# First graph layer: in the odd batch of a pair, three of the seven cells fetched by indirect DMA instead of two

### What does this kernel compute?

```python
def spmm(edge_row, edge_col, edge_val, m):
    gathered = edge_val[:, None] * m[edge_col]
    return jax.ops.segment_sum(gathered, edge_row, num_segments=N_NODES)
h = spmm(src, dst, edge_weight, x @ W1)
h = jax.nn.relu(h)
out = spmm(src, dst, edge_weight, h @ W2)
x = _layernorm(x + out, axis=-1)
```

### What was edited?

In the second (odd) batch of each pair, three cells instead of two take their rows by indirect DMA, and four instead of five by matmuls. In the even batch it stays at two and five.

```diff
-JQ = (2, 2)
+JQ = (2, 3)
 JP = (SJ - JQ[0], SJ - JQ[1])
 QA = (0, JQ[0])
 QP = JQ[0] + JQ[1]
```

### What did one profiled run look like?

The page is one execution under the profiler, slowest core; times in us unless marked ns, Lnnn a source line. Parts: engine busy times, 40 slices in busy tenths (PEclk is TensorE's granted clock), DMA queues, the critical chain, the costliest instruction groups (busy, mean ns, idle before and its releaser), DMA issues. The chain is left out here.

```text
span 13505.0 us, 273288 instructions
## 1 busy us (share of the span) xinstructions
PE 8341.1 (62%) x86757; PEld 7333.9 (54%) x86793; DVE 6297.6 (47%) x23205; ACT 2543.3 (19%) x7197; POOL 5954.0 (44%) x6063
## 2 busy tenths in 40 slices
PE   5877777777777777732222234777773455555555
PEld 5867777776777777422222233666662344444443
DVE  8964444444444444521111125555555455555556
ACT  3531111112111111300000001111111222232323
POOL 4633333332333333056666651555551555555552
PEclk8888888888888888865555566888886555565565
DMA  1013333333333333521111113222222111111113
GB/s 49 26 46 87 87 87 85 87 87 102 87 87 87 87 85 87 182 66 46 46 45 46 46 51 98 79 78 78 78 80 66 38 39 39 39 39 39 39 39 60
DMA packets 814543, 917.55 MB, mean 68 GB/s; under 512 B 134629, under 2 KB 709837, under 8 KB 814093
## 3 DMA queue, kind: packets, MB, share of 16 engines
q1 hardware_dynamic: 630566, 527.69, 13.5%
q0 software_dynamic: 183424, 382.54, 11.9%
q10 hardware_dynamic: 487, 6.55, 0.1%
HBM read 788.24 MB, written 134.42 MB: 68 GB/s over the span
## 5 line engine op out<-in xcount | busy, mean ns | idle before, releaser
L1191 PE MATMUL psum<-ring 128*128 128x128 bf16 x23640 | 2055.3, 257 | 1010.9 <-issue 931.0
L1191 PEld LDWEIGHTS psum<-ring 128*128 128x128 bf16 x23640 | 1852.7, 119 | 1214.8 <-issue 1163.3
L477 POOL DMA_INDIRECT ring<-att_table,idx x1592 | 1549.4, 973 | 1319.8 <-ACT idx L464 724.2
L477 POOL DMA_INDIRECT ring<-rel_table,idx x1568 | 1489.5, 950 | 782.7 <-issue 462.5
L544 PE MATMUL psum<-sel,ring 128*128 128x128 f32 x3136 | 654.9, 398 | 1642.6 <-DVE sel L513 1148.9
L1128 DVE TENSOR_SCALAR ring<-sel,iota_col 128x640 bf16<-128x640 bf16 x1576 | 536.4, 383 | 2252.1 <-PE psum L1191 2215.4
L544 PEld LDWEIGHTS psum<-sel,ring 128*128 128x128 f32 x3136 | 620.2, 305 | 1677.9 <-DVE sel L513 1173.4
L1135 DVE TENSOR_SCALAR state<-iota_row,state 128x128 f32<-128x128 f32 x5488 | 1495.2, 362 | 0.0
L1114 POOL DMA_INDIRECT ring<-gcn_table,idx x784 | 742.8, 948 | 1482.6 <-PE psum L1191 1257.4
L1114 POOL DMA_INDIRECT ring<-rows,idx x784 | 743.0, 948 | 1474.7 <-PE psum L1191 1249.8
L1381 POOL DMA_INDIRECT state<-hyp_table,state x980 | 948.0, 967 | 878.9 <-ACT state L1466 560.9
(11 more groups left out here) (406 smaller groups left out, 14137.2 us busy)
## 6 DMA issues: line engine op xcount, KB each, us to landing
ring<-xparts SPq DMA_DIRECT2D x987, 192.0 KB
sel<-drow SPq DMA_DIRECT2D x788, 160.0 KB
rel_table<-tout SPq DMA_DIRECT2D x98, 512.0 KB, 2.6
ring<-srow SPq DMA_DIRECT2D x199, 192.0 KB
ring<-att_table,idx POOLq DMA_INDIRECT x1592
ring<-rows SPq DMA_DIRECT2D x56, 448.0 KB
ring<-rel_table,idx POOLq DMA_INDIRECT x1568
xparts<-state SPq DMA_DIRECT2D x28, 672.0 KB, 3.6
```

The lines of the kernel that those rows point to most:

```text
L477: pool.indirect_dma_start(out=ring[:, u, k, 0:width], out_offset=None, in_=table, in_offset=bass.IndirectOffsetOnAxis(ap=idx[:, u, k:k + 1 ...
L1191: last = nc.tensor.matmul(rowsP[v][:, j * P:(j + 1) * P], reach[v][:, t, j * P:(j + 1) * P], xwin[u][:, t, i, :], start=(t + i == 0), stop ...
```

### What were the times without the change?

| | us |
|---|---|
| median of 3 runs | 13517.04 (13513.74 to 13540.29) |
| the profiled execution's own time | 13506.83 |
| its span | 13505.0 |
| TensorE matmuls busy, all stages | 8341.1 |
| GpSimd busy, all stages | 5954.0 |
| L1206 matmuls, both groups of rows | 1059.2 + 503.6 |

### What did the forecast say?

TensorE was taken to bound both passes, with idle gaps during indirect DMAs. A gap 1.25 us longer less 0.49 us of matmuls gave +0.76 us a pair, +298 us over 392 pairs: 13815, stated as 13800 us, range 13310 to 14120.

### Did it help?

Slower: a run takes 3.8% more time than it did.

The changed kernel took 14051.49 us (median of 8 runs, 14038.33 to 14064.01), the kernel before 13528.38 us on the same chip (8 runs): ratio 1.0385, 95% interval 1.0373 to 1.0396. It is slower by 523 us, 1.33 us in each of the 392 pairs. The profiled execution took 14018.57 us, its span is 14016.8 us, against 13505.0 before.

The account below looks back on a forecast made before the run.

Parts of the forecast that it names:

- TensorE sets the pace, but stands idle 2.4 us a pair while the pair's indirect DMAs are under way: Both passes: other engines wait for TensorE's gathers; its gather matmuls idle 931.0 us unexplained, 2.4 us in each of 392 pairs.
- It ends with the last of them: Gather after each scatter: the remaining matmuls follow about 1 us after the pair's last indirect DMA was issued.
- The prediction's rival: Gap comes from window loads or instructions between scatter and gather; fifth DMA hides, 192 us saved, 13325 us; faster 0.40.
- TensorE is short of instructions: Gap after each scatter: TensorE lacks instructions while indirect DMAs are under way, doing nothing for a whole microsecond.
- Six matmuls fewer save 0.49 us a pair: Gather: 6 of 60 matmuls a pair removed, 0.35 us at full clock or 0.63 at half, 0.49 taken.
- The gap grows by 1.25 us: Gap after the scatter: a fifth indirect DMA, 1.25 us after the fourth, lengthens it if it ends with the last.
- The clock can add to this: TensorE's clock fell from 1.00 to 0.50 in one pair's gap of two, gather then 2.7 us longer; may reach most pairs.
- the upper end of the range: Whole kernel: 14120 us, if a longer gap brings the clock's fall to most pairs.
- The sum without it: Whole kernel: net +0.76 us a pair, times 392 is +298 us, giving 13815 us, without the clock's fall.
- the two effects that the sum had: Each pair: six gather matmuls removed, 0.49 us saved, and a gap 1.25 us longer; net +0.76 us.

### Why was the prediction right, and where its sum fell short?

The main cause: the fifth indirect DMA of a pair keeps TensorE starved of matmuls for longer, and the longer starvation drops its clock to 1.2 GHz in nearly every pair. The starved stretch, from TensorE's first pause after a pair's first indirect DMA to the end of the last such pause, grew from 3.22 to 4.71 us (medians), and pairs with over 1 us at that clock from 61% to 98%. Added alone to the kernel before, with its result unused, that DMA made the kernel slower by a factor of 1.0689, while leaving out six gather matmuls a pair alone gave 0.9875; the change has both and came to 1.0385. One DMA fewer than before gave 0.9457, although it costs six matmuls more. (Ratios are to the kernel before on the same chip; the change ran on one chip, the other runs on a second.)

- *TensorE sets the pace, but stands idle 2.4 us a pair while the pair's indirect DMAs are under way.* Right. The idle time follows them: with the DMAs issued a gather earlier, it moved out of the gather matmuls (0.3 us unexplained in all) into the scatter's (919.4 us).
- *It ends with the last of them.* Right. Read from two pairs, it holds for the other pairs too: TensorE resumed 1.03 us (median) after the last issue before, 1.06 after the change. The prediction's rival had the gap come from the window loads, or from the instructions between scatter and gather. The loads are out: in the trace of before a pair's last load packet ended 2.09 us (median) ahead of the last issue's end, 3.1 us before TensorE resumed. The instructions are out as well: they were the same when the DMAs went out a gather earlier, and the idle time moved. Nor is it GpSimd's being busy: a memset of 1.35 us where the fifth DMA would stand gave a ratio of 1.0004. Nor the bytes: a fifth DMA of 64-byte rows cost as much (1.0712) as one of 512 (1.0689). A pair's last data packet came about 0.5 us after TensorE had resumed, so it doesn't wait for the last of the data either.
- *TensorE is short of instructions.* Only half shown. In the kernel's program a gather waits for semaphores only ahead of its first matmul. In a pair of before the pauses of 1.21 and 1.18 us came behind that matmul (the three lines below: start, duration, engine, line, idle time before), so no semaphore of the kernel holds TensorE there. But in the 2,100 us of the first pass that were read, no packet moved on the instruction queues either. What in the issue of an indirect DMA slows TensorE's own issue stays open.

```profile
2012.74 0.22 PE L1191 MATMUL psum<-ring 128*128 128x128 bf16 x1 [0.38 <-issue]
...
2014.16 0.27 PE L1191 MATMUL psum<-ring 128*128 128x128 bf16 x2 [1.21 <-issue]
...
2015.62 6.03 PE L1191 MATMUL psum<-ring 128*128 128x128 bf16 x57 [1.18 <-issue]
```

- *Six matmuls fewer save 0.49 us a pair.* Close: 0.40 us when left out alone.
- *The gap grows by 1.25 us.* Near: its median grew by 1.49 (3.22 to 4.71), its mean by 1.36. But eleven matmuls trickle through it instead of three, so TensorE lost less than its length.
- *The clock can add to this.* This is the step that failed, in size: the text saw that a longer gap may bring the half clock to most pairs, and left it out of the sum, for the upper end of the range alone. It did come to most: pairs with over 1 us of it went from 61% to 98%, and its time from 3.05 to 5.11 us a pair. Outside the starved stretch TensorE's busy time at half clock rose from 2.65 to 4.05 us a pair. A gather matmul came every 56 ns at full clock and every 107 ns at half, so by estimate the clock cost 0.66 us a pair more, 260 us in all. The sum without it was 298 us, and 523 were measured; hence 13800 us against 14051.49, inside the range by 69 us. The prediction shows no sum for the upper end of the range, so that it held is partly luck.

By the same counts the measured 1.33 us a pair is made up of 1.36 us more in the starved stretch, 0.66 of the clock and 0.07 of other idle time, less 0.77 us of work outside the stretch (the six matmuls, and seven more that now run inside it). So the two effects that the sum had came to 0.59 us a pair, where it forecast 0.76, and the missing term was the clock.

The Trainium skill's page "TensorE: Matmul & The Clock Gate", section "HAM oscillation — how this bites in real kernels", describes this form of loss: a wait that recurs in every round lets the clock fall each time, so that every round starts at the low level. The traces agree: over a thousand us of the first pass the mean granted clock was 0.99 with three indirect DMAs a pair, 0.87 with four, 0.79 with five.

The Trainium skill's page "Perfetto Trace Analysis", section "DMA Instruction — SWDGE (GPSIMD)", says that the profile ends such an instruction when its descriptors are written, not when the data has moved. The trace agrees: a pair's last data packet ended 1.51 us (median) after the last issue's record.

The effects don't add up separately: 0.0689 - 0.0125 is 0.0564, and the change cost 0.0385. Six matmuls are worth more in a kernel that runs longer at half clock. The traces fit this: of the two kernels with five DMAs a pair, the one with six matmuls fewer had 4.05 instead of 5.01 us a pair of busy time at half clock outside the stretch, and as much at full clock (4.16 and 4.15), though on different chips.

### What carries over to other kernels?

An engine that is off the path by its busy share can still hold the one that is on it: look at where the bottleneck's idle time ends, over all rounds, and at what else ends there. Where such a gap already halves TensorE's clock in part of the rounds, put the clock into the likeliest sum, not into the range, for a gap that grows tips the rest; and try the other direction, since one DMA fewer won 5.4% here where one more lost 3.9%.

### What was unexpected of the hardware?

- Indirect DMAs of 128 rows held up TensorE's issue by their number, not their bytes: 0.94 us on GpSimd for rows of 64 and of 512 bytes, ratios 1.0712 and 1.0689. All of them had 128 rows, so whether the DMAs or their rows count wasn't told apart.
- TensorE went on for some time from the start of a series of them before it first stopped: 39 matmuls and 2.5 us (medians) before and after the change, 38 and 2.4 with three DMAs a pair.
- The mean granted clock fell as the stretch in which TensorE is held to a few matmuls grew: at 1.80 us a pair it was 0.99, at 3.22 it was 0.87, at 4.71 it was 0.79. Its length alone doesn't set it: with the fifth DMA added and no matmul left out the stretch was 4.53 us and the clock 0.77.
